# QKV weight loads among the first tile's rows, block 2 normalized in the last attention iteration, and an earlier first down addition

## The edit

The first of six QKV weight loads is issued alone, the second once two row blocks have their statistics, the rest after four. Block 2 of the FFN is loaded, normalized, rounded and transposed around the end of the last attention iteration instead of in pair 0; pair 0 then takes block 3 where block 2 was, and the row sums of pair 1 come before `gate_0` of its last unit. In every pair the first addition of a down result moves ahead of the sum `s1_sum`, the output rows for it are loaded after three transposes instead of eight, `DN_FILL` starts unit 2 one product later, and GpSimd's `rstd_ffn` of the second block stands four ring loads later.

```diff
@@ -39,7 +39,7 @@
 
 GU_OPERAND = (0, 1, 3, 4, 5, 6, 2)
 DN_OPERAND = (0, 1, 3, 5, 4, 6, 2)
-DN_FILL = ((0, 0, 0, 0, 0, 0, 0), (0, 6, 4, 6, 4, 6, 6), (0, 0, 5, 7, 7, 7, 8), (6, 6, 6, 7, 7, 7, 7))
+DN_FILL = ((0, 0, 0, 0, 0, 0, 0), (0, 6, 4, 6, 4, 6, 6), (0, 0, 0, 8, 8, 8, 8), (7, 7, 7, 7, 7, 7, 6))
 
 QUANT_SLOTS = (1, 4, 6, 8, 10, 12, 13, 15, 16, 18, 19)
 
@@ -243,8 +243,6 @@
 
                 if k == 0:
                     sync.wait_ge(SM["t_xnT"], 8 * nt)
-                if k == 2:
-                    sync.wait_ge(SM["t_qkv"], 24 * nt)
                 sync.wait_ge(SM["a_xf"], k + 1)
                 if k >= 4:
                     sync.wait_ge(SM["t_gu"], 28 * (k // 2 - 1))
@@ -331,6 +329,8 @@
                             sync.wait_ge(SM[f"s_qo{p}"], 16 * stores_in_slot(p, NQ))
                         sync.wait_ge(SM["s_tq"], 32 * 16)
                         load_gu(3)
+                        xq_transpose(2)
+                        load_xn(3)
                         sync.wait_ge(SM["t_S"], 2 * nt)
                         load_gu(4)
                     if it >= 1 and c in (12, 17):
@@ -353,12 +353,14 @@
                     store_out(p - 2, 1)
                     store_out(p - 2, 0)
                 if p >= 1:
-                    for i in range(1, 8):
+                    for i in range(1, 3):
                         hq_transpose(p - 1, i)
                     load_out(p - 1, 0)
+                    for i in range(3, 8):
+                        hq_transpose(p - 1, i)
                     load_out(p - 1, 1)
                 for k in (2 * p + 2, 2 * p + 3):
-                    if k < ntot:
+                    if 2 < k < ntot:
                         xq_transpose(k)
                         if k + 1 < ntot:
                             load_xn(k + 1)
@@ -439,11 +441,13 @@
             g.memset(c_nhalf[:], -0.5)
             g.memset(c_bias[:], 0.0).then_inc(SM["g_zero"], 1)
             g.drain()
-            for j in range(3):
-                load_wqkv(j)
-            for s in range(NSUB):
-                rstd_first(s)
-            for j in range(3, 6):
+            load_wqkv(0)
+            rstd_first(0)
+            rstd_first(1)
+            load_wqkv(1)
+            rstd_first(2)
+            rstd_first(3)
+            for j in range(2, 6):
                 load_wqkv(j)
             g.dma_start(out=wproj[0:64, :].rearrange("d (h f) -> d h f", h=16),
                         in_=wprojT_h.rearrange("(h d) f -> d h f", d=64)).then_inc(SM["s_wp"], 16)
@@ -475,6 +479,8 @@
                         rstd_ffn(0)
                     if it == nt - 1 and c == 15:
                         rstd_ffn(1)
+                    if it == nt - 1 and c == 23:
+                        rstd_ffn(2)
             def load_ring(j, h):
 
                 w = 28 * j + h
@@ -505,15 +511,15 @@
                         h_scale_round(j, i)
                     for h in range(6, 8):
                         load_ring(j, h)
-                if 2 * p + 2 < ntot:
+                if 1 <= p < npair - 1:
                     rstd_ffn(2 * p + 2)
                 if p >= 1:
-                    for h in range(8, 14):
+                    for h in range(8, 18):
                         load_ring(j, h)
-                if 2 * p + 3 < ntot:
+                if p < npair - 1:
                     rstd_ffn(2 * p + 3)
                 if p >= 1:
-                    for h in range(14, 28):
+                    for h in range(18, 28):
                         load_ring(j, h)
                 if p < npair:
                     for h in range(6):
@@ -879,6 +885,7 @@
                 if g in (1, 3):
                     expo(a, 1, g // 2)
             take_p1(0)
+            x_round(2)
             for g in range(4, 8):
                 vT_ev(a, g)
             av_ev(a, 0, 0)
@@ -911,9 +918,7 @@
                     h_round(j, 7)
                 silu_0(n)
                 if u == 1 and 2 * p + 2 < ntot:
-                    x_round(2 * p + 2)
-                if u == 2 and p == 0:
-                    x_round(3)
+                    x_round(2 * p + 2 if p else 3)
                 silu_1(n)
                 if u == 0 and p >= 1:
                     h_round(j, 3)
@@ -1204,7 +1209,10 @@
                         ln_stats(1)
                     if it == nt - 1 and c == 17:
                         act_quant(1)
+                    if it == nt - 1 and c == 22:
+                        ln_stats(2)
             x_sums(0)
+            act_quant(2)
             a = nt - 1
             soft1(a, 1, 0)
             soft1(a, 1, 1)
@@ -1228,9 +1236,6 @@
                 j = p - 1
                 if u == 2 and p >= 1:
                     s2_sum(j)
-                    add_out(j, 0)
-                if u == 2 and p == 0 and ntot > 3:
-                    ln_stats(3)
                 if u == 3:
                     if p >= 1:
                         add_out(j, 3)
@@ -1239,11 +1244,9 @@
                         act_quant(2 * p + 3)
                 up_1(n)
                 if u == 1 and 2 * p + 2 < ntot:
-                    ln_stats(2 * p + 2)
-                    act_quant(2 * p + 2)
+                    ln_stats(2 * p + 2 if p else 3)
+                    act_quant(2 * p + 2 if p else 3)
                 if u == 2:
-                    if p == 0:
-                        act_quant(3)
                     if p >= 1:
                         s4_sum(j)
                         add_out(j, 1)
@@ -1252,7 +1255,7 @@
                 if u == 3:
                     if p >= 1:
                         add_out(j, 4)
-                    if p >= 1 and p + 1 < npair:
+                    if p + 1 < npair:
                         x_sums(p + 1)
                 gate_0(n)
                 if u == 3 and p >= 1:
@@ -1261,6 +1264,7 @@
                 up_0(n)
                 h_mul(n, 0)
                 if u == 1 and p >= 1:
+                    add_out(j, 0)
                     s1_sum(j)
                 if u == 2 and p >= 1:
                     add_out(j, 2)
@@ -1269,8 +1273,6 @@
                 h_mul(n, 1)
                 if u == 3:
                     h_scale(2 * p + 1)
-                    if p == 0:
-                        x_sums(1)
                     if p >= 1:
                         add_out(j, 7)
             j = npair - 1
```

## The program it belongs to

```python
x = x + proj(attention(qkv(layernorm(x)))) + bproj   # 16 heads of 64; scores between the heads of one token
# layer 2, on h = layernorm(x):
gate = silu(bitlinear(h, w_gate))     # 1024 -> 4096
up   = bitlinear(h, w_up)
x = x + bitlinear(gate * up, w_down)  # 4096 -> 1024
# bitlinear: rows rounded to 8 bits by their own maximum, weights rounded to -1, 0, 1 times a scale
```

## Baseline

| | before |
|---|---|
| median of 3 runs | 3774.08 us |
| the profiled execution | 3784.93 us |
| its span (slowest core; all cores 3738.5 to 3782.7 us) | 3782.7 us |
| PE / DVE / ACT / POOL busy | 93% / 71% / 40% / 31% |
| PE busy, 0 to 40 us / 1327 to 1354 us / 1354 to 1385 us | 4.23 us / 13.11 us / 21.25 us |
| granted clock, 1327 to 1354 us / 1354 to 1385 us | 0.82 / 0.83 |
| PE busy, 1640 to 3680 us | 1977.01 of 2040 us |
| second tile's rows (`x_ln<-x`) in the chain of waits | 25.64 us, from 50.70 us |

### Its profile

The page is one execution under the profiler, slowest core; times in us unless marked ns, Lnnn a source line. Parts: engine busy times, 40 slices in busy tenths (PEclk is TensorE's granted clock), DMA queues, the critical chain, the costliest instruction groups (busy, mean ns, idle before and its releaser), DMA issues.

```text
span 3782.7 us, 90445 instructions; the slowest of 8 cores (3738.5 to 3782.7 us)
## 1 busy us (share of the span) xinstructions
PE 3518.6 (93%) x34498; PEld 1952.6 (52%) x34498; DVE 2677.4 (71%) x3545; ACT 1509.5 (40%) x1922; POOL 1177.6 (31%) x1634
## 2 busy tenths in 40 slices
PE   5999999998898979999999999999999999999997
PEld 4777777766776534444444444444444444444442
DVE  2444348887788667787777877877777777777773
ACT  2555553323333333344334433443344334433441
POOL 1111112333333123343334333433343334333433
PEclk9999999999999989999999999999999999999998
DMA  8666755556656656777677767786767777867776
GB/s 174 199 192 200 214 182 174 183 188 197 187 165 182 205 134 167 175 174 173 158 176 185 182 171 174 174 186 166 178 167 180 171 176 173 189 164 177 164 178 173
DMA packets 504167, 674.14 MB, mean 178 GB/s; under 512 B 364160, under 2 KB 364416, under 8 KB 501888
## 3 DMA queue, kind: packets, MB, share of 16 engines
q0 software_dynamic: 108720, 366.04, 35.9%
q1 hardware_dynamic: 395024, 302.32, 32.5%
HBM read 501.49 MB, written 89.13 MB: 156 GB/s over the span
## 4 chain that ended last, share of the span: by engine, by line
PE 65%; DMA 11%; DVE 9%; DVEq 8%; issue 5%; ACT 1%; SPq 1%; POOL 0%; ACTq 0%; POOLq 0%
PE pp L682 30%; PE pp L705 14%; PE pp L551 12%; PE pp L630 5%; DMA xk<-xnb 5%; DVE m L1122 2%; DMA ring<-wdn_scr 2%; DVE q L1021 2%; DMA xnb<-xnew_scr 1%; DMA x_ln<-x 1%; DVEq L1120 1%; DVEq L1020 1%; DVEq L1147 1%; PE pp L533 1%; DVE T L1097 1%
## 5 line engine op out<-in xcount | busy, mean ns | idle before, releaser
L705 PE MATMUL pp<-ring,dA 128*128 128x512 fp8e4 x3584 | 882.2, 382 | 88.8 <-DVE outb L1148 38.3
L682 PE MATMUL pp<-wgu,xk 128*128 128x512 fp8e4 x4096 | 948.9, 380 | 0.0
L483 POOL DMA_DIRECT2D ring<-wdn_scr x896 | 496.1, 555 | 1109.5 <-PE pp L705 990.5
L551 PE MATMUL pp<-xn_fm,wqkv_sb 128*64 128x256 bf16 x6144 | 756.7, 280 | 16.4 <-issue 11.7
L553 PE MATMUL pp<-xn_fm,wqkv_sb 128*64 128x256 bf16 x6144 | 757.5, 280 | 6.2 <-issue 6.2
L682 PE MATMUL pp<-wgu,xS 128*128 128x512 fp8e4 x3072 | 731.3, 383 | 29.5 <-DVE T L1097 19.3
L551 PEld LDWEIGHTS pp<-xn_fm,wqkv_sb 128*64 128x64 bf16 x6144 | 661.3, 112 | 72.5 <-issue 48.0
L553 PEld LDWEIGHTS pp<-xn_fm,wqkv_sb 128*64 128x64 bf16 x6144 | 661.4, 112 | 8.7 <-issue 8.7
L682 PEld LDWEIGHTS pp<-wgu,xk 128*128 128x128 f16 x4096 | 400.6, 98 | 485.4 <-issue 5.2
L705 PEld LDWEIGHTS pp<-ring,dA 128*128 128x128 f16 x3584 | 347.9, 98 | 537.3 <-issue 138.5
L682 PEld LDWEIGHTS pp<-wgu,xS 128*128 128x128 f16 x3072 | 301.4, 99 | 403.7 <-issue 57.0
(11 more groups left out here) (104 smaller groups left out, 3307.9 us busy)
## 6 DMA issues: line engine op xcount, KB each, us to landing
ring<-wdn_scr POOLq DMA_DIRECT2D x896, 256.0 KB, 4.5
x_ln<-x SPq DMA_DIRECT2D x64, 512.0 KB, 6.6
stage<-wuT POOLq DMA_DIRECT2D x64, 512.0 KB, 4.8
stage<-wgT POOLq DMA_DIRECT2D x64, 512.0 KB, 5.2
x_res<-x SPq DMA_DIRECT2D x64, 512.0 KB, 10.6
stage<-wdT POOLq DMA_DIRECT2D x64, 512.0 KB, 4.6
xnew_scr<-x_res SPq DMA_DIRECT2D x64, 512.0 KB, 5.9
xnb<-xnew_scr SPq DMA_DIRECT2D x64, 512.0 KB, 4.1
```

The lines of the kernel that those rows point to most:

```text
L483: g.dma_start(out=ring[w % 6][:], in_=wdn_h[DN_OPERAND[h // 4], :, 4 * (h % 4):4 * (h % 4) + 4, :].rearrange("p m f -> p (m f)")).then_inc ...
L551: t.matmul(bank[0:64, hh * 256:(hh + 1) * 256], w, xf[:, m * 512:m * 512 + 256], start=(m == 0), stop=(m == 7))
L682: ins = t.matmul(bank[:, h * 512:(h + 1) * 512], row[:, m * 128:(m + 1) * 128], w[:, m * 512:(m + 1) * 512], start=(m == 0 and i in (0, 1, ...
L705: ins = t.matmul(P[4 + i % 2][:], rows[i][:, m * 128:(m + 1) * 128], ring[w % 6][:, (m % 4) * 512:(m % 4 + 1) * 512], start=(m == 0 and i ...
```

## A guess before measuring

TensorE was taken to bound the kernel almost everywhere, so only its idle time counted: 9 us start, 16 seam, 40 FFN pairs, 2 end, sum 67; 3774 - 67 = 3707 us. Predicted 3708 us, range 3682 to 3750.

## Measured

Faster: a run takes 2.7% less time than it did.

The kernel after takes 0.9732 of the time before (95% interval 0.9703 to 0.9762): its executions took 3676.54 and 3678.42 us, those before 3773.49, 3774.08 and 3791.48 us. Two further executions of the kernel after, one of the kernel before (3843.24 us) and some of the experiments' were of a slower state, where one die shows a lower granted clock; they are left out, and where a profile is of that kind only the other die's cores are read. The forecast was 3708 us, 3682 to 3750: the direction was right, the gain about one and a half times the forecast one.

What follows compares the result with a forecast made beforehand.

Steps and rivals of the forecast that it cites:

- The pairs: FFN pairs: TensorE's waits for down additions and late ring pieces, 66 us scaled to 31 pairs; about 40 us should go.
- the rival by which VectorE's next sums would eat the gain: VectorE and single `xnb` push waits to next block's sums, weights come late; all gains eaten, 3785 us; no separate chance.
- The seam between attention and FFN: TensorE's waits for block 2's normalization (13.41 us) and pair 1's row sums (9.75 us) both go; net gain 16 us.
- the counter-cost: Last tile's softmax: VectorE's added block 2 work delays TensorE, 5.7 us statistics and quantizing plus about 3 us load wait.
- The start: Before the first QKV matmul: one weight load ahead of the rows brings it some 15 us earlier; 9 us kept.
- The end: Kernel's end: the output load no longer follows eight transposes, gaining about 2 us.

## Looking back

### Why the direction was right and the gain too small

**Main cause.** The kernel became faster mainly because TensorE hardly waits any more inside the 31 FFN pairs that carry a down product: that stage, from the first down matmul to the end of the gate and up products, shrank from 2313.1 to 2241.8 us (median of the cores), 71 of the 96 us by which the profiled spans differ (medians 3758.6 and 3663.0). With the four edits of the pairs alone (fill table, first addition, load of the output rows, `rstd_ffn`) the kernel took 0.9809 of the time before, with start and seam unchanged.

The fill table did most of it. It starts the down matmuls of unit 2 one product (1.73 us) later, and it ended the regular waits for VectorE, one of about 0.8 us in every pair and one of 0.56 us in about half of them: alone it took the stage to 2264.5 us, and the final kernel with the old table back took 2285.6 us there. GpSimd's `rstd_ffn`, put four ring loads later, gave a smaller part: with it back in its old place the stage took 2259.1 us, in one profile. GpSimd then stood 254 us of 2000 waiting for VectorE's row statistics, ahead of the ring loads (289 us before, 11 after). Ring pieces were late by only 0.5 to 9.7 us per core, though, where it had been 13 to 29; the larger part of the added idle time lies in a longer wait for VectorE's sum of a gate product (median of the cores 18 us, 10 in the final kernel), and why that grew is open. The two effects, 49 us for the table alone and 27 us for all the rest without the table, come to 76, near the 71 of both; the 27 hold the earlier load of the output rows too, which was not tried by itself. Moving the first addition gave nothing beside the new table: with it put back alone, the stage took 2242.3 us.

**The pairs, forecast at 40 us, were the step that failed: they gave 71.** The forecast of 3708 us was a sum of four gains: 9 us at the start, 16 at the seam, 40 in the pairs, 2 at the end. For the pairs the prediction took the right waits, 57.1 us in a window of 2000 us, scaled them to 66 us (by its own 26 and 31 pairs it is 68) and took off a good third, "since part will reappear at the next wait". Too little in two ways.

- Little reappeared. From 1420 to 3580 us TensorE was idle 53.8 to 67.9 us per core before (2160 us less its busy time; median 60.6) and 5.8 to 15.8 us after (median 10.1), now for VectorE's sum of a gate product, for which it had waited 4 us before. So about 6 us reappeared, and that is what came of the rival by which VectorE's next sums would eat the gain. Scaled to the stage 54 us of idle time went. The regular waits were short, nearly all about 1 us or less, and the new table starts the down matmuls 1.73 us later, so they went whole, not in part.
- A wait costs more than its idle time. After most of the long ring waits TensorE runs at half clock for a while. This is core 2 of the kernel before, its PE timeline around one, and the two regular waits of a later pair:

```profile
1808.51 1.89 PE L682 MATMUL pp<-wgu,xk 128*128 128x512 fp8e4 x8
1810.24 1.24 PE L705 MATMUL pp<-ring,dA 128*128 128x512 fp8e4 x5
1816.42 1.01 PE L705 MATMUL pp<-ring,dA 128*128 128x512 fp8e4 x2 [4.94 <-DMA ring<-wdn_scr]
1817.23 3.62 PE L682 MATMUL pp<-wgu,xS 128*128 128x512 fp8e4 x8
1820.64 2.56 PE L705 MATMUL pp<-ring,dA 128*128 128x512 fp8e4 x8
1823.04 1.89 PE L682 MATMUL pp<-wgu,xk 128*128 128x512 fp8e4 x8
...
1957.19 1.24 PE L705 MATMUL pp<-ring,dA 128*128 128x512 fp8e4 x5 [0.82 <-DVE outb L1148]
...
1971.73 0.59 PE L705 MATMUL pp<-ring,dA 128*128 128x512 fp8e4 x2 [0.56 <-DVE outb L1148]
```

The same stretch as windows (bounds, length, then busy us and instructions of PE, PEld, DVE, ACT, POOL; granted clock, DMA share, GB/s):

```profile
1807.00:1812.00 5.00, 4.48 (x21) 1.85 (x19) 3.55 (x7) 0.01 (x1) 1.75 (x3) 1.00 0.01 3
1812.00:1816.30 4.30, 0.00 (x0) 0.00 (x0) 3.87 (x4) 1.13 (x1) 2.35 (x5) 0.87 0.76 143
1816.40:1821.40 5.00, 4.98 (x12) 1.75 (x13) 0.31 (x1) 0.40 (x1) 0.00 (x0) 0.50 0.46 184
1822.00:1827.00 5.00, 5.00 (x25) 2.29 (x24) 4.48 (x5) 1.12 (x2) 1.85 (x4) 1.00 0.52 105
```

The granted clock goes from 1.00 to 0.50, and the eight matmuls that take 1.89 us at 1.00 take 3.62. Over the 1420 to 3580 us the matmuls at the lower clock cost 3 to 10 us per core before (median 6) and nothing on seven cores after (1.7 us on the eighth). Every gap also hides about 0.16 us: eight matmuls in an unbroken row take 1.73 us, but 1.89 when the last one's end is shown; with some 65 gaps per core before and 16 after, that is 8 us. Scaled to the stage, 54 + 7 + 8 = 69 us, against 71 measured.

Part 1 of "TensorE: Matmul & The Clock Gate" in the Trainium skill has the array at 1.2 GHz when it has been idle and at 2.4 GHz when busy. The trace agrees: 0.50 after that wait, 1.00 before it and 5 us later.

**The seam between attention and FFN, forecast at 16 us, gave 17.** From the last QKV matmul to the first down matmul it took 121.1 us before and 104.2 after, and 104 to 105 in every kernel that kept its edits. TensorE's waits for block 2's normalization (13.41 us) and for the row sums of pair 1 (9.75 us) went, and the counter-cost is in the trace about as forecast, 8 us where some 9 had been put: VectorE waits 3.35 us for block 2 and spends 5.5 us on it (2.4 us of statistics and 3.1 us of quantizing), and TensorE's wait for the transposed values (`v_th`) grew from 4.1 to 12.0 us.

**The start, forecast at 9 us, is only partly settled.** The first QKV matmul was to come some 15 us earlier, of which 9 would be kept. It comes 11.9 us earlier, and the first transposes of V, among the second tile's slots, at 100.0 instead of 109.9 us, so about 10 us are kept by then. At the last QKV matmul, median of the cores, 7 us are left between the two profiles (1258.9 and 1252.3 us); but a third profile, with only the pairs' four edits and so nothing changed ahead of the FFN, had 1247.2 us there. The scatter is as large as the gain, and what is left of it at the end was not measured.

**The end, forecast at 2 us, gave nothing:** from the last products to the end it took 64.1 us before and 64.9 after. The output rows are loaded earlier, but TensorE still waits there for the last transposes, 15.4 us in the slowest core after (12.6 before).

### What to carry to other kernels

When the row of waits shows the same short wait in every pass, compare its length with the time that the change opens ahead of it: here 1.73 us ahead of a wait of 0.8 us removed it whole, and of 61 us of idle time only about 6 came back elsewhere. Check that by the lower bound: 72 matmuls take 15.54 us in the chain of waits of the kernel before, so the stage's 10,321 matmuls need 2228 us, and 2313.1 could lose 85; it lost 71. And of several edits aimed at one wait, the one that moves the consumer later can make the one that moves the producer earlier worthless: here a table of numbers did what the moved addition was named for.

### What the runs showed that I had not expected

- One late ring piece costs much more than its wait: after 4.94 us of idle the next 18 matmuls took 6.6 us (1816.42 to 1823.04) instead of 18 x 0.216 = 3.9, so the stall cost another 2.7 us. Regular waits of 0.56 to 0.8 us left the clock at 1.00 (as in the 3 us after each of the two shown above).
- With one weight load ahead of them instead of three, the second row block arrived at 16.78 instead of 28.70 us, though the rows themselves were issued at the same time in both.
- The attention stage, with the same instructions, took 1219.1 us in the profile of the kernel before and 1207.5 in that of the same kernel with only the pairs' four edits (medians of eight cores): 12 us of scatter in one stage, as large as the start's whole gain.
